# Two-layer graph network, second edge stage: nine row buffers, gathers eleven groups ahead, dense blocks two groups ahead

### What is the reference?

```python
def L0(x):      # first layer
    agg = segment_sum(x[src] * w[:, None], dst, N)
    o = leaky(x * agg @ W1 + b1) + leaky(agg @ W2 + b2)
    return o * rsqrt(max(sum(o * o, 1), 1e-12))

def L1(x):      # second layer: the edge index is (src, dst), messages come from dst
    m = ffn(x[dst], W1p, b1p, W2p, b2p) * w[:, None]
    agg = segment_sum(m, src, N)
    o = ffn(concat([x, agg]), W1u, b1u, W2u, b2u)
    return o * rsqrt(max(sum(o * o, 1), 1e-12))

x = layernorm(x + L0(x))
x = layernorm(x + L1(x))
```

### What was edited?

The ring of `box` has nine buffers, not six. `LEAD`, the number of groups whose gathers GpSimd issues before its first scatter, is `SB + 2` and so goes from 8 to 11; the gathers left are spread over the same rounds as before. The request for dense block i waits, beside the wait for the free buffer, until VectorE has multiplied group i-3.

```diff
-                SB, SY, SW, SM = 6, 4, 3, 3
+                SB, SY, SW, SM = 9, 4, 3, 3
                 LEAD = SB + 2
...
                             s = i % SB
                             wait(sp, added, i - SB + 1)
+                            wait(sp, multiplied, 3 * (i - 2))
                             rows, p, g = chunk(table_rows, i)
```

### What did one profiled run look like?

One profiled execution on the slowest core, in us unless ns is written; L12 is line 12 of the kernel. 1 busy time (PEld: TensorE's weight loads), 2 busy tenths in 40 slices (PEclk: granted clock), 3 DMA queues, 4 the chain that ended last, 5 costly groups with the idle time before them and its releaser, 6 DMA issues. The chain is left out here.

```text
span 3020.2 us, 39815 instructions
## 1 busy us (share of the span) xinstructions
PE 2158.7 (71%) x12006; PEld 1682.4 (56%) x12006; DVE 2215.3 (73%) x5824; ACT 1067.2 (35%) x1964; POOL 2341.8 (78%) x1770
## 2 busy tenths in 40 slices
PE   2126655555555544278988898989888888799997
PEld 1026555555554544256666666666666666566664
DVE  2149998888888885547777777777767777388888
ACT  0000000000000000034455444544544455388887
POOL 7767788888888888747788777777878877488888
PEclk9999555555555555579999999999999999799998
DMA  9868888888888776457777777777777776456664
GB/s 224 202 143 193 193 180 180 181 172 185 182 176 171 160 147 136 92 162 176 165 169 174 174 168 167 169 171 171 165 174 170 171 166 144 95 189 209 205 206 158
DMA packets 1035723, 516.32 MB, mean 171 GB/s; under 512 B 540224, under 2 KB 998000, under 8 KB 1035512
## 3 DMA queue, kind: packets, MB, share of 16 engines
q1 hardware_dynamic: 764616, 372.57, 46.7%
q0 software_dynamic: 143888, 76.97, 19.5%
q10 hardware_dynamic: 127008, 64.23, 7.3%
HBM read 269.84 MB, written 243.78 MB: 170 GB/s over the span
## 5 line engine op out<-in xcount | busy, mean ns | idle before, releaser
L304 PE MATMUL sums<-xg,weigh 128*128 128x64 f32 x1960 | 438.6, 417 | 601.7 <-ACT ms L327 278.0
L304 PEld LDWEIGHTS sums<-xg,weigh 128*128 128x128 f32 x1960 | 424.5, 328 | 636.5 <-issue 533.8
L557 POOL DMA_INDIRECT state<-ms,sidx x391 | 624.5, 1597 | 179.0 <-issue 108.3
L260 POOL DMA_INDIRECT table<-ms,sidx x391 | 617.8, 1580 | 156.4 <-issue 117.7
L372 DVE TENSOR_SCALAR weigh<-rowp,key,ew 128x128 f32<-128x128 f32 (+3 forms) x784 | 424.3, 605 | 296.5 <-remote 155.7
L538 POOL DMA_INDIRECT box<-table,node_dst x391 | 395.5, 1011 | 141.5 <-issue 108.2
L247 POOL DMA_INDIRECT xg<-in_x,node_src x391 | 380.8, 974 | 120.6 <-issue 111.6
L327 ACT ACTIVATE ms<-sums 128x256 f32<-128x256 f32 x98 | 37.7, 385 | 1168.2 <-DMA table<-ms,sidx 846.8
L588 PE MATMUL z_p<-turned_s,wz 128*128 128x512 f32 x588 | 344.0, 669 | 118.3 <-ACT turned_s L670 72.8
L378 DVE SCALAR_TENSOR_TENSOR seen<-rowp,key,earlier 128x128 f32<-128x128 f32 (+3 forms) x784 | 384.0, 549 | 0.0
L767 DVE TENSOR_REDUCE v<-sq_o 128x12 f32<-128x780 f32 x98 | 94.7, 966 | 286.5 <-ACT sq_o L682 203.6
(11 more groups left out here) (97 smaller groups left out, 3673.8 us busy)
## 6 DMA issues: line engine op xcount, KB each, us to landing
box<-table SPq DMA_DIRECT2D x97, 768.0 KB
joins<-weigh ACTq DMA_DIRECT2D x98, 640.0 KB
weigh_in<-joins SPq DMA_DIRECT2D x98, 640.0 KB
table<-rows SPq DMA_DIRECT2D x97, 512.0 KB
pair<-state SPq DMA_DIRECT2D x97, 512.0 KB, 3.9
xin<-in_x SPq DMA_DIRECT2D x97, 256.0 KB
state<-y SPq DMA_DIRECT2D x97, 256.0 KB
out<-y SPq DMA_DIRECT2D x97, 256.0 KB, 2.2
```

The source lines that it names most:

```text
L260: pool.indirect_dma_start(out=table[:, :], out_offset=bass.IndirectOffsetOnAxis(ap=sidx[0][:, i:i + 1], axis=0), in_=ms[k % MR][:, b, :], ...
L304: last = pe.matmul(sums[k % 2][:, a * D:(a + 1) * D], block_of(0, k, b)[:, a * P:(a + 1) * P], xg[:, k * WT + b, :], start=b == a, stop=b ...
L557: pool.indirect_dma_start(out=state[:, :], out_offset=bass.IndirectOffsetOnAxis(ap=sidx[1][:, at:at + 1], axis=0), in_=ms[k % SM][:, b, :] ...
```

### What were the times without the change?

| | |
|---|---|
| median of three runs | 3010.25 us (3010.03 to 3017.72) |
| the profiled execution's own time | 3021.93 us, span 3020.2 us |
| busy over the span | PE 71%, DVE 73%, ACT 35%, POOL 78% |
| second stage | from about 1,280 to 2,617 us |
| 1,400 to 2,520 us | POOL busy 543.87 us in scatters and 342.42 us in gathers; DMA share 0.76, granted clock 0.97 |

### What was predicted before the run?

The chain VectorE, TensorE, ScalarE was taken to set the pace in most rounds of the second stage, GpSimd close behind. 3010 - 6 (steady work) - 4 (start) = 3000 us, range 2972 to 3038.

### Did it help?

Run time stayed within half a per cent, up by 0.31%.

| | before | with the change |
|---|---|---|
| median of 42 runs each | 3012.17 us (2998.59 to 3035.41) | 3022.81 us (3008.73 to 3039.19) |
| ratio to before | 1 | 1.0031, 95% interval 1.0018 to 1.0044 |
| span of the profiled execution | 3020.2 us | 3025.0 us |

The change makes the kernel slower by 0.31 per cent, about 9 to 11 us. The forecast was 3000 us and faster; the range held the time, its direction did not hold.

A forecast was written before the change was run, and what follows sets the result against it.

The forecast's parts named there:

- twelve gathers moved to the start cost nothing: Start of the second stage: twelve gathers leave the steady loop for GpSimd's idle 11.3, 9.1 and 9.9 us; no cost counted.
- The term of 4 us at the start: Start of the second stage: three dense blocks asked for, not six, so first gathers meet less traffic; 4 us gained.
- The term of 6 us: Second stage's steady loop: 15 us off GpSimd's work, about 6 us credited because the chain rarely waits for GpSimd.
- The join block, forecast to land in time by under 1 us: Steady rounds: asked for about 1.9 us later, the block lands near 1922, before the join at 1923.16.
- The way to the slower side: Steady rounds: join block about 0.4 us late in each of some 90, TensorE stands, 3000 + 35 = 3035 us; slower 0.33.

The follow-up runs named there:

- the gathers spread: The change with gathers of groups 6 to 10 released only after earlier adds, 24 first, then at most 8 in a row: 0.9892, again 0.9876 of the kernel before.

### Why was the prediction wrong?

**The main cause.** The change is slower because its nine buffers let GpSimd issue 36 gathers in one unbroken run at the start of the second stage, where six buffers stopped it after 24, and while such a run goes on, and up to 5 us behind its end, the other engines get what TensorE hands over many microseconds late (how late is a number of the traces, why is not known; the first handovers of a run are not late). The first group's outputs reached ScalarE 26.0 us after the recorded end of their matmuls, against 12.1 us before; the eleventh group was added 186.5 us after the first gather, against 170.6. All four profiles with the long run, or with its gathers in runs of 24 and 20, had such a start (184.5 to 186.9 us); with 12 and then 28 gathers it was 179.5. With nine buffers but without the change's other part, the wait of the dense requests on VectorE's multiply, the kernel was 14.8 us slower than before, which is the loss of its start. With the same gathers broken up into 24, 8, 8 and 4 the start took 165.2 us in one profile and 176.4 in another. That kernel took 2975.07 us where the change took 3023.03 us on the same chip, but of these 48 us the profiles put 19.3 on the start and 33.1 on the steady rounds, for reasons that are open.

**The step that failed: twelve gathers moved to the start cost nothing, since GpSimd is idle there.** The sum had no term for them. The room was there, 30 us of idle time in three pieces. But the ring of nine buffers does not put the gathers into those pieces; it lengthens the first run from 30 to 45 us. I asked whether GpSimd had the time and not who else works during the run. The two kernels with one pause show it best: with the pause after 24 gathers the first add was back at 40.8 us and the next rounds took 20.3 and 24.3 us; with the pause after 12 the first square was not held at all and the second was held 10.5 us.

**The term of 4 us at the start: wrong, with the wrong sign.** It took ScalarE's wait of 15.8 us before its first square for memory traffic, which three dense blocks instead of six would shorten. The wait grew to 31.6 us. It ended 3.2 us after the last of 24 gathers was issued and 5.2 us after the last of 36, with the DMA engines 28 per cent busy in between. The trace of the kernel before had shown it: the wait outlasted the dense blocks by about 14 us and ended 3.2 us after the last gather. Without the wait on the multiply, all dense blocks asked for at once, the wait was 30.9 us, so how the dense blocks are asked for does not matter here.

**The term of 6 us for fifteen microseconds taken off GpSimd's steady work: not borne out everywhere.** The eighty steady rounds took 11.4 us less in the first pair of profiles, but between the medians of 42 executions each only 5.3 us of gain are left beside the start's 15.9. On a second chip (3023.03 against 3011.87 us), less about 14 us for its start, 2 to 3 us are left, and with nine buffers but without the new wait, on a third, none. What was gained shrinks the loss of 14 to 16 us to the measured 9 to 11.

**The join block, forecast to land in time by under 1 us: right.** TensorE's waits for it sum to 3.3 us, in four rounds, over 1,120 us. Between its last recorded landing and the join lay 1.0 us in the median with the change and 2.8 us before. The way to the slower side that the prediction named, the join block late in every round for 35 us, did not happen; the kernel was slower for another reason. So it was luck that the range held the time: its upper end, 3038 us, stood by the 3035 us of that join block.

**The wait on the multiply costs something.** Alone, with six buffers, the new wait of the dense requests on VectorE's multiply made the kernel 1.0025 of before (interval 1.0014 to 1.0036), with an unharmed start. Its eighty steady rounds took 1027.1 us, about 9 more than estimated for the kernel before on that chip; where in a round, is open. It does not add up with the rest: nine buffers without it gave 1.0044, all together 1.0031 and 1.0034. The ratios come from different chips, and the steady rounds of one and the same kernel differ by up to 43.5 us (1005.9 and 1049.4 with the gathers spread, on two chips).

**What stays open.** What holds the handovers is not known; these runs show that it goes with long runs of gathers, some fifteen gathers into the run with the change and about nine in the run of 28, and that in runs of eight no handover came more than about 1.5 us late. A run in which GpSimd issues gathers that move almost no data would tell the issuing from the transfers, and was not made. Nor is it shown why the spread start brings eighty steady rounds from 1039.0 to 1005.9 us. What changed with it is the holds before the squares: over these rounds they sum to 72 us with the change and 39 us with the gathers spread (79 us before). In the ten profiles this sum goes from 39 to 79 us and the rounds from 1005.9 to 1052.9 us in nearly the same order. In the steady rounds the holds may come of the gathers, or of the dense blocks, join blocks and stores asked for in the same round; no run tells these apart.

### What carries over to other kernels?

An idle engine is free room only if its work doesn't slow the others: before moving indirect DMAs into one long run, look at what the other engines wait for during the runs that are already there. If a wait's releaser is "remote", or a consumer starts long after the recorded end of what it waits for, set the wait beside every other engine's timeline and see what ends with it. When a deeper ring lets a producer run ahead, bound how much it may do in one go, not only how far it may get: here pauses after 24, 32 and 40 gathers shortened the start by 19 us and turned 1.0034 into 0.9876, the larger part of it in steady rounds that no theory here had foreseen.

### What did the runs show of the hardware?

- A handover from TensorE came up to 26.0 us after the recorded end of the matmuls while GpSimd issued gathers of 128 rows of 768 bytes, one every 1.25 us. It fell on output matmuls, transposes and products alike (waits of 9.20, 9.67 and 9.88 us before copies and a bias in three kernels).
- It did not fall on the first handovers of a run: with the change they came within 0.1 us until 15 gathers had been issued. In runs of eight gathers the squares started 0.04 us after the recorded end of their matmuls.
- Smaller holds stand in the steady rounds. In seven of the ten profiles more than half of the squares that were held over 0.5 us started 3.7 to 3.9 us after the end of the last gather issued (56 of 62 with the pause after 24 gathers, 52 of 56 without the wait on the multiply); in the first profiles of the kernel before and of the change it was 27 of 56 and 21 of 50.
- The steady rounds of one program can differ by more than the change under study is worth: the same spread kernel ran at 2968.94 and at 3022.94 us, and its eighty steady rounds took 1005.9 us in one profile and 1049.4 us in the other.
